# Second tile of the first down block accumulated ahead of a weight maximum, three token sums moved from GpSimd to VectorE

**Profile.** One profiled execution on the slowest core, in us unless ns is written; L12 is line 12 of the kernel. 1 busy time (PEld: TensorE's weight loads), 2 busy tenths in 40 slices (PEclk: granted clock), 3 DMA queues, 4 the chain that ended last, 5 costly groups with the idle time before them and its releaser, 6 DMA issues.

```text
span 760.0 us, 9771 instructions
## 1 busy us (share of the span) xinstructions
PE 700.2 (92%) x3362; PEld 339.8 (45%) x3362; DVE 499.5 (66%) x837; ACT 391.5 (52%) x632; POOL 98.0 (13%) x112
## 2 busy tenths in 40 slices
PE   3466579989999999999999999999999999999998
PEld 2355454434444444444444444444444444444443
DVE  6999966997765665576556655665576556544443
ACT  5679866826546544644365445544454456334430
POOL 2455481201100200020001000010002000000000
PEclk9997669999999999999999999999999999999999
DMA  9300005201100300030002000110011000000112
GB/s 317 129 1 0 1 1 160 90 1 56 55 1 1 111 0 1 2 110 1 1 1 97 14 1 0 65 47 0 0 55 55 0 0 0 1 0 1 56 68 98
DMA packets 17108, 30.44 MB, mean 40 GB/s; under 512 B 800, under 2 KB 2984, under 8 KB 17072
## 3 DMA queue, kind: packets, MB, share of 16 engines
q1 hardware_dynamic: 16896, 29.89, 11.2%
q10 hardware_dynamic: 176, 0.09, 0.0%
HBM read 25.78 MB, written 4.19 MB: 39 GB/s over the span
## 4 chain that ended last, share of the span: by engine, by line
PE 81%; DVE 9%; ACT 3%; issue 3%; DMA 1%; POOL 1%; SPq 0%; DVEq 0%; ACTq 0%; POOLq 0%
PE ps L1552 14%; PE ps L1553 14%; PE ps L1554 14%; PE ps L1578 11%; PE ps L1580 11%; PE ps L1582 11%; DVE arena_t L912 2%; DMA xa<-in_x_dram 1%; DVE arena_t L922 1%; DVE ps L904 1%; PE ps L1493 1%; PE ps L1494 1%; PE ps L1495 1%; DVE arena_y L1110 1%; DVE bn L877 1%
## 5 line engine op out<-in xcount | busy, mean ns | idle before, releaser
L1552 PE MATMUL ps<-arena_y,arena_v 128*128 128x512 f16 x512 | 194.1, 379 | 2.7 <-DVE xa L1241 2.7
L1553 PE MATMUL ps<-arena_y,arena_v 128*128 128x512 f16 x512 | 194.0, 379 | 0.0
L1554 PE MATMUL ps<-arena_y,arena_v 128*128 128x512 f16 x512 | 194.0, 379 | 0.0
L1291 DVE SCALAR_TENSOR_TENSOR arena_v<-arena_t,scale,arena_v 128x512 f16<-128x512 f32 x112 | 86.5, 772 | 118.2 <-ACT arena_v L818 118.2
L1241 DVE SCALAR_TENSOR_TENSOR xa<-ps,rwd,xa 128x512 f32<-128x512 f32 x128 | 95.7, 748 | 66.7 <-PE ps L1554 66.1
L814 ACT ACTIVATE arena_t<-arena_t,bias,gsc 128x512 f32<-128x512 f32 x84 | 68.2, 812 | 100.6 <-DVE arena_t L1327 53.2
L818 ACT ACTIVATE arena_v<-arena_t,scale 128x512 f16<-128x512 f32 x112 | 81.1, 724 | 4.9
L1552 PEld LDWEIGHTS ps<-arena_y,arena_v 128*128 128x128 f16 x512 | 50.1, 98 | 63.9 <-DVE xa L1241 3.1
L1554 PEld LDWEIGHTS ps<-arena_y,arena_v 128*128 128x128 f16 x512 | 50.1, 98 | 60.4
L1553 PEld LDWEIGHTS ps<-arena_y,arena_v 128*128 128x128 f16 x512 | 50.1, 98 | 60.0
L581 POOL TENSOR_TENSOR arena_s<-stage 128x512 f32<-128x512 f32 x7 | 8.9, 1271 | 370.3 <-DMA stage<-in_L_ffn_w_dram 344.9
(11 more groups left out here) (218 smaller groups left out, 1129.8 us busy)
## 6 DMA issues: line engine op xcount, KB each, us to landing
stage<-in_L_ffn_w_dram SPq DMA_DIRECT2D x15, 1024.0 KB, 5.2
arena_v<-in_ctx_dram SPq DMA_DIRECT2D x4, 1024.0 KB, 14.0
out_dram<-xa SPq DMA_DIRECT2D x16, 256.0 KB, 2.0
xa<-in_x_dram SPq DMA_DIRECT2D x3, 1024.0 KB, 12.0
xa<-in_x_dram SPq DMA_DIRECT2D x4, 256.0 KB, 3.4
stage<-in_L_ffn_w_dram SPq DMA_DIRECT2D x4, 256.0 KB, 3.7
b2b<-in_L_ffn_b_dram SPq DMA_DIRECT2D x2, 256.0 KB, 7.0
b1rows<-in_L_ffn_b_dram ACTq DMA_DIRECT2D x1, 64.0 KB
```

What stands on the lines that cost most here:

```text
L1291: nc.vector.scalar_tensor_tensor(hl[:, n, f, :], g32[:, slot, :], scale[:, par, HID:HID + 1], hh[:, n, f, :], ALU.mult, ALU.subtract).then ...
L1552: nc.tensor.matmul(psB[t], hid_h, w2h[:, par, f, :], start=(f == 0), stop=False)
L1553: nc.tensor.matmul(psB[t], hid_h, w2l[:, par, f, :], start=False, stop=False)
L1554: last = nc.tensor.matmul(psB[t], hid_l, w2h[:, par, f, :], start=False, stop=(f == FT - 1))
```

**Old kernel.**

| | before |
|---|---|
| median of 3 runs | 762.71 us (762.46 to 762.71) |
| profiled execution's own time | 761.74 us |
| its span | 760.0 us |
| TensorE busy | 700.2 us, 92% |
| VectorE busy | 499.5 us, 66% |
| ScalarE busy | 391.5 us, 52% |
| GpSimd busy | 98.0 us, 13% |
| the chain that ended last | TensorE 81%, VectorE 9%, ScalarE 3% |
| GpSimd's 7 float32 sums of weight parts, 128x512 | 1271 ns each |

**Reference program.**

```python
x = x + wkv(time_decay, time_first, layernorm(x), ctx)       # x: 8 x 256 x 512
t = layernorm(x).reshape(2048, 512)
logits = t @ gate_w.T
_, sel = top_k(logits.sum(axis=0), 2)          # 2 of 8 experts, the same for all tokens
rw = softmax(logits[:, sel], axis=1)
h = gelu(einsum('nd,kdf->knf', t, w1[sel]) + b1[sel])        # d 512, f 2048
y = einsum('knf,kfd->knd', h, w2[sel]) + b2[sel]
x = x + einsum('nk,knd->nd', rw, y)
```

**Modification.** Unit 0's sums 7, 8 and 9 go from GpSimd to VectorE: sum 7 behind the maximum of the second weight tile, sums 8 and 9 behind the scale of the hidden part and ahead of the maximum of the second weights. GpSimd's sum 4 moves behind its last normalization, and its wait for the routing's result goes. In `plain`, VectorE makes unit 1's sum 5 behind the accumulation of the first down tile, and the accumulation of the second down tile stands ahead of `early_w1(1)`.

```diff
@@ GpSimd
-                if t is not None and TILES - 6 <= t < TILES - 1:
+                if t is not None and TILES - 6 <= t < TILES - 2:
                     token_form(t - (TILES - 6))
-            for n in range(5, 8):
-                token_form(n)
-            pool.wait_ge(l_ready, TOPK)
-            for n in range(8, 10):
+            for n in range(4, 7):
                 token_form(n)
@@ VectorE
-            def token_form(n):
-
-                wait(dve, xf2_ready, n - (n in (1, 4)))
-                out, plus, minus, op = form_sum(1, n)
-                nc.vector.tensor_tensor(out, plus, minus, op).then_inc(xf2_ready, 1)
+            def token_form(k, n):
+
+                done = (xf_ready, xf2_ready)[k]
+                wait(dve, done, n - (n in (1, 4)))
+                out, plus, minus, op = form_sum(k, n)
+                nc.vector.tensor_tensor(out, plus, minus, op).then_inc(done, 1)
@@ start
                 for f in range(1, FT):
                     bound_tile(f)
+                    if f == 1:
+                        token_form(0, 7)
                     low_w1(0, 0, f - 1)
@@ start
                 scales(HID, HID + 1, 0, HID + 1).then_inc(de_ready, 1)
+                for n in range(8, 10):
+                    token_form(0, n)
                 dve.wait_ge(d_w2, 16)
@@ plain
                 begin_down(0, 0, 0)
-                for n in range(6):
-                    token_form(n)
+                for n in range(5):
+                    token_form(1, n)
                 collect(0, 0, 0, 0)
+                token_form(1, 5)
                 up_low(0, 0, 1, 0)
+                collect(0, 0, 0, 1)
                 early_w1(1)
-                collect(0, 0, 0, 1)
                 up_low(0, 0, 1, 1)
...
                 for n in range(6, 10):
-                    token_form(n)
+                    token_form(1, n)
```

**Effect.** New time over old: 0.9952, so close to no change.

| | before | after |
|---|---|---|
| median, 6 runs each | 762.46 us (761.69 to 762.71) | 758.70 us (758.25 to 759.16) |
| ratio, 95% interval | | 0.9952 (0.9939 to 0.9965) |
| profiled execution's own time | 761.74 us | 758.64 us |
| its span | 760.0 us | 756.9 us |
| VectorE busy | 499.5 us | 499.6 us |

The change makes the kernel 3.76 us faster (2.7 to 4.7 us by the interval). The two profiled executions differ by 3.10 us, less than the medians do; the experiments show why.

A forecast was written before the change was run, and what follows sets the result against it. The prediction took TensorE to set the pace where the change acts. Its terms, -2.66 + 0.45 + 0.1 - 0.3 = -2.4 us, took 762.7 to 760.3 us, range 759.5 to 761.5.

The forecast's parts named there:

- The gap returns whole: Ahead of the first down block's fourth tile: earlier accumulation of the second tile frees its bank in time, returning 2.66 us.
- a lower clock as a price: Strongest opposing case: VectorE runs late, the hole reopens, an added TensorE gap lowers the clock: 763.0 us; slower: 0.03.
- The price of the moved sums at the second weights' maximum: Two moved sums ahead of that maximum on VectorE delay its value to about 136.45; TensorE asks at 136.05: about 0.45 us.
- The 0.1 us at the next chunk's scales: VectorE, some 0.6 us late, has the scales' values near 162.75; TensorE arrives near 162.7: 0.1 us more.
- The 0.3 us from the normalization: GpSimd's last normalization no longer stands behind a sum, so the routing starts some 0.3 us earlier.
- GpSimd's absence from the routing: Shortens VectorE's work in the rest of the routing, but ScalarE's first weight tile hangs on TensorE's forms: counted as nothing.

**Why the prediction was right in its direction and too small in its size.**

The forecast was 760.3 us, 759.5 to 761.5; 758.70 us were measured. The main cause of the measured fall is the order on VectorE: the second down tile's accumulation ahead of the next weight maximum. With that alone the kernel took 758.33 us beside 762.79, and the sums moved alone left it at 763.07 us. It takes away TensorE's gap of 2.66 us, and the spell at half clock that follows this gap in part of the executions.

- **The gap returns whole.** TensorE waited 2.66 us ahead of the fourth down tile, until VectorE had accumulated the second, whose PSUM bank the fourth takes; the forecast had all of it come back, and it did. The accumulation began at 152.32 and was over at 153.06, and TensorE took the bank at 153.97 without a wait. Counted from start to start, between TensorE's sum for the hidden part's scale (near 131 us) and that for the next chunk's scales, the profile with the order alone is 2.83 us shorter (30.05 against 32.88).
- **The term that was mis-sized is this same one: what the gap costs.** It was put at its idle time, 2.66 us. Behind it TensorE's clock drops to half in part of the executions. Of four profiles with this gap, three show it: half clock for about 3 us, and 1.40, 1.44 and 1.69 us lost until the next scales' sum. The one that shows none was the first profile of the kernel before, the only one to be read for the forecast; its execution took 761.74 us where the median was 762.46. With the gap filled by twelve useless matmuls, in the old order, the fourth tile started as late as before (157.19 against 157.13) and the median fell by 1.07 us (0.5 to 1.9); its profile has no slow matmul there. As an estimate, 1.07 us over the 1.5 us that a drop costs on average makes it happen in some 7 executions of 10, which goes with three profiles of four. The forecast did name a lower clock as a price, but only of a gap that the change might add, and not of the one that it removes. Its likeliest fall of 2.4 us and the low end of its range, 759.5 us, both lacked this 1.1 us. The Trainium skill, "TensorE: Matmul & The Clock Gate", Part 1, says that the clock has these two levels by how busy the engine has lately been, and that the number of slow matmuls at a kernel's start differs between runs of one kernel. Here it differs behind a gap too: none in one profile of the unchanged kernel, nine in the other.
- **The price of the moved sums at the second weights' maximum, forecast at 0.45 us, was right.** From TensorE's sum for the hidden part's scale to that for the second weights it took 4.49 us (131.11 to 135.60) in place of 4.02 us, 0.47 us more.
- **The 0.1 us at the next chunk's scales: right in the total, in another place.** VectorE's value was done at 161.66 and TensorE's sum started at 161.74, with no idle time listed, so there was no wait; the margin is nil. But from TensorE's sum for the hidden part's scale, near 131 us, to that sum the changed kernel takes 30.63 us and the order alone 30.05: the moved sums cost 0.58 us where 0.55 were forecast. With two of them put behind the maximum of the second weights the stretch took 30.60 us and the kernel 758.82 us, because a wait of 0.38 us at the next scales' values came in place of the other.
- **The 0.3 us from the normalization: right in the traces, 0.25 us.** TensorE waited 0.77 us for it in place of 1.02. In the median of a kernel with this alone, 762.44 beside 762.79, the interval of -1.0 to +0.5 us can't show it.
- **GpSimd's absence from the routing, counted as nothing: so in the profile read, not in all.** VectorE's two products for the bias went from 1.49 us together to 0.63 us, but the first weight maximum then waited 0.44 us for its transfer, and TensorE listed no wait for that maximum's value, before or after. The Trainium skill, "SBUF — State Buffer", "SBUF: two separate sides", has VectorE and GpSimd share one pair of ports, which VectorE needs for an operation with two inputs from SBUF while a GpSimd operation reads SBUF; the 1.49 and 0.63 us agree. Where TensorE's clock rose early, TensorE did wait for VectorE's value of the first weight tile: 0.68 us with the order alone, 0.95 us with GpSimd's sum 4 alone moved, and only 0.21 us with the sums off GpSimd. From the sum of the logits to the sum near 131 us these three took 19.29, 19.28 and 18.68 us, so in such executions the absence is worth some 0.6 us, as an estimate from these three profiles.

TensorE was 0.92 us ahead at 131 us in the profile after, more than the 0.25 us explain. The rest lies in the clock: the last four transposes took 0.66 us and not 1.11, and ten matmuls behind the sum of the logits were slow, not twelve. This varies by chance. In four profiles of kernels that are the same up to there (the kernel before twice, the order alone, the filled gap) 12, 11, 7 and 10 matmuls were slow, and the order alone was 0.65 us ahead at 131 us (131.38 against 132.03), with a granted clock of 0.78 from 113 to 119 us where the kernel before had 0.62.

What adds up: 2.83 for the gap, 1.07 for the clock behind it and 0.25 for the normalization, less 0.58 for the moved sums, is 3.57 us, against 3.76 measured (2.7 to 4.7). For the order alone it is 3.90 us against 4.46 (3.4 to 5.4).

Open: each sum lies inside its interval, but what is left over, 0.2 and 0.6 us, has no cause shown. Whether the moved sums cost the changed kernel anything in all isn't settled either: the traces say 0.58 us lost and 0.25 us gained, more in executions with an early clock, while the medians, 758.70 us with the sums and 758.33 us without, were each taken beside their own runs of the kernel before and their intervals overlap. In how many executions the clock drops behind the gap is known only from the four profiles and from the 1.07 us.

**What to carry to other kernels.**

When an engine's only wait in a long dense stretch is to be removed, count with it the slow clock that may follow it (here 1.07 us on a gap of 2.66), even where the profile at hand shows none: compare the profiled execution's own time with the median, and take a second profile. Order the list of the engine that frees a buffer by who waits for it; a maximum for the next chunk can stand behind. Work taken from an idle engine and given to one that another engine soon waits for costs at that wait (here 0.58 us for 1.4 us of sums), and moving it a little further only moved the wait.

**What the runs showed of the hardware.**

Behind the same gap of 2.65 to 2.66 us, between stretches of gapless matmuls at full clock, the place of the first slow matmul varied: it was the very first in two profiles, the sixth in another (158.30, 1.1 us after the start at 157.21), and none was slow in the fourth. The slow spell then lasted 2.8, 2.8 and 3.5 us. Waits of 0.31 and 0.38 us in such stretches were followed by no drop. Twelve matmuls that compute nothing useful made the kernel 1.07 us faster, with the fourth tile starting as late as before.
